# Attention with half-array score products, three units weighed whole in 32 bits, and low halves on GpSimd alone

### What is the reference?

```python
x: (2, 2048, 512) float32            # 16 heads of 64, one shared key/value head
xn = ln(x, g_norm)
q  = l2norm(xn @ Wq) * q_scale       # (b, 16, n, 64)
k, v = split(xn @ Wkv)               # one head; a null key and value are put in front
k  = l2norm(k) * k_scale
sim = 8 * q @ k.T + rel_pos_bias     # bias from a small network, by distance
attn = softmax(causal(sim))
o   = ln((attn @ v) @ Wout, g_out)
x + quantized_ternary_ffn(o)
```

### What does the change do?

The low term of the scores is computed with 64 rows for each head instead of 128, in two halves of the array addressed by their position; it leaves out the product of the two low halves. Two units are scored one after the other, with the second unit's low term directly behind the first one's, and then their two weighing slots follow. Key block 3 gets its values in 32 bits too, and the three full units that meet it (3, 19 and 31) are weighed in one 32-bit product, without a low half. GpSimd makes all the other 37 low halves, and VectorE none. The ones column moves between the high and the low values, so that a low half meets 65 columns (high values, ones). The drain on VectorE takes the first 65 columns with the null part in one operation and adds the low values in a second.

```diff
-DVE_LOW = (7, 11, 22, 27)
-POOL_LOW = tuple(k for k in range(NU) if k not in DVE_LOW)
+WHOLE_KEYS = (3,)
+WHOLE = tuple(k for k, (i, j) in enumerate(UNITS) if j in WHOLE_KEYS and j < 4 * i)
+POOL_LOW = tuple(k for k in range(NU) if k not in WHOLE)
...
+        vals_w = sb("vals_w", [P, len(WHOLE_KEYS), VW], F32)
...
+                    if t in WHOLE_KEYS:
+                        at = vals_w[:, WHOLE_KEYS.index(t), :]
+                        act.activation(at[:, 0:DH], ps[:, 7, 2 * P:2 * P + DH], ACT.Copy, scale=mask_r[:, g:g + 1]
+                                       ).then_inc(b_vw, 1)
+                        act.activation(at[:, DH:VW], mask_r[:, g:g + 1], ACT.Copy, scale=WSCALE).then_inc(b_vw, 1)
...
-                    dve.tensor_tensor(denom[:, i % 2, t0:t0 + n], acc[:, :, 2 * DH],
-                                      null_tmp[:, i % 2, t0:t0 + n, DH], ALU.add).then_inc(o_den, 1)
-                    dve.wait_ge(o_added, 3 * m + q + 6)
-                    dve.tensor_tensor(o_part[:, 0:n, :], acc[:, :, DH:2 * DH],
-                                      null_tmp[:, i % 2, t0:t0 + n, 0:DH], ALU.add).then_inc(o_low, 1)
+                    part = o_part[:, t0:t0 + n, :]
+                    dve.wait_ge(o_rec, m + 1)
+                    dve.wait_ge(o_added, 3 * m + q + 4)
+                    dve.tensor_tensor(part, acc[:, :, 0:VW], null_tmp[:, i % 2, t0:t0 + n, :], ALU.add).then_inc(o_part_in, 1)
+                    dve.wait_ge(o_part_in, 3 * m + q + 1)
+                    dve.tensor_tensor(o_sum[:, i % 2, t0:t0 + n, :], acc[:, :, VW:VS], part[:, :, 0:DH], ALU.add
+                                      ).then_inc(o_added, 1)
...
-                        if k - 2 in DVE_LOW:
-                            low_part(hp, k - 2)
...
+                def full(hp, k, start):
+
+                    i, j, c0 = unit(k)
+                    for e in range(2):
+                        last = pe.matmul(ps[:, 2 * (k % 2) + e, c0:512], kT[:, 0, j * P:(j + 1) * P],
+                                         qT[:, 2 * hp + e, 512 * i + c0:512 * i + 512], start=start, stop=not start)
+                    return last
+
+                def halves(hp, k, start):
+
+                    i, j, c0 = unit(k)
+                    for e in range(2):
+                        last = pe.matmul(ps[:, 2 * (k % 2) + e, c0:512], kT[e * DH:(e + 1) * DH, 1, j * P:(j + 1) * P],
+                                         qT[e * DH:(e + 1) * DH, 2 * hp + e, 512 * i + c0:512 * i + 512],
+                                         start=start, stop=not start, tile_position=(e * DH, 0))
+                    return last
+
+                def score_two(hp, k):
+
                     n = (b * HP + hp) * NU + k
-                    i, j, c0 = unit(k)
                     pe.wait_ge(biased, n - 1 + CB)
...
+                    full(hp, k, True)
+                    halves(hp, k, False).then_inc(scored, 1)
+                    pe.wait_ge(biased, n + CB)
+                    halves(hp, k + 1, True)
+                    full(hp, k + 1, False).then_inc(scored, 1)
...
+                    if k in WHOLE:
+                        for t in tiles:
+                            last = pe.matmul(
+                                ps[:, sum_bank(i, q), (t % SUMS) * VS:(t % SUMS) * VS + VW],
+                                probs[:, rings[0], t % 2, (t // 2) * P:(t // 2 + 1) * P],
+                                vals_w[:, WHOLE_KEYS.index(j), :], start=False, stop=False, skip_group_check=True)
+                        if q == 2:
+                            last.then_inc(pv_done, 1)
+                        return
...
+                            w = (VS, VW)[part]
                             last = pe.matmul(
-                                ps[:, sum_bank(i, q), (t % SUMS) * VS:(t % SUMS + 1) * VS],
-                                parts[:, rings[part], e, s * P:(s + 1) * P], vals[:, j, :],
+                                ps[:, sum_bank(i, q), (t % SUMS) * VS:(t % SUMS) * VS + w],
+                                parts[:, rings[part], e, s * P:(s + 1) * P], vals[:, j, 0:w],
...
-                        for k in range(NU):
-                            score(hp, k)
+                        for k in range(0, NU, 2):
+                            score_two(hp, k)
                             weigh_slot(hp, k)
+                            weigh_slot(hp, k + 1)
```

More of the change, by code:

```diff
@@ L68 @@
 LRING = 8
-WORK = 16912
+WORK = 16928
 OUT_AT = 4096
@@ L220, in build @@
         null_tmp = carve(work, 2, 8 * VW).rearrange("p u (t d) -> p u t d", t=8)
-        o_part = carve(work, SUMS, DH)
+        o_part = carve(work, 8, VW)
         o_sum = carve(work, 2, 8 * DH).rearrange("p u (t d) -> p u t d", t=8)
@@ L235, in build @@
         rinv = sb("rinv", [P, 2, H + 1], F32)
-        denom = sb("denom", [P, 2, 8], F32)
         rec = sb("rec", [P, 2, 8], F32)
@@ L328, in build @@
             "b_qn", "b_kn", "b_hi", "b_khi", "b_lo", "b_klo", "b_turned", "b_cd", "b_snd", "b_pn"))
[L329 to L332, removed]
+        tab_ld, scored, biased, expd, pv_done, summed, null_ready, o_part_in, o_added, o_rec, o_stored = (
+            sem(n) for n in ("tab_ld", "scored", "biased", "expd", "pv_done", "summed", "null_ready", "o_part_in",
+                             "o_added", "o_rec", "o_stored"))
+        low_pool, b_vh, b_vl, b_vw = (sem(n) for n in ("low_pool", "b_vh", "b_vl", "b_vw"))
         c_Td, c_yTd = ([sem(f"{n}{u}") for u in range(2)] for n in ("c_Td", "c_yTd"))
@@ L751, in store_o @@
                     m = (b * HP + hp) * NB + turn(i)
-                    act.wait_ge(o_rec, m + 1)
+                    act.wait_ge(o_rec, m + 2)
                     act.wait_ge(o_added, 3 * m + 3 + 6)
@@ L808, in _ @@
             for s, n in ((b_xn, 2), (b_qn, 2), (b_ss, 1),
-                         (b_vl, 1), (b_snd, 2), (b_rinv, 2), (biased, CB), (o_added, 6), (c_y1, 2), (c_fin, 2),
+                         (b_vl, 1), (b_snd, 2), (b_rinv, 2), (biased, CB), (o_added, 6), (o_rec, 1), (c_y1, 2), (c_fin, 2),
                          (c_zn, 2), (c_as, 2), (c_yq, 1)):
@@ L959, in ones @@
                     if t == 0:
-                        dve.tensor_scalar(vals[:, :, 2 * DH:VS].rearrange("p t o -> p (t o)"),
+                        dve.tensor_scalar(vals[:, :, DH:VW].rearrange("p t o -> p (t o)"),
                                           mask_r[:, b * NT:(b + 1) * NT], WSCALE, None, ALU.mult).then_inc(ones_set, 1)
@@ L1030, in b_values @@
                     dve.wait_ge(b_vh, g + 1 + 1)
-                    dve.scalar_tensor_tensor(out=vals[:, t, DH:2 * DH], in0=v,
+                    dve.scalar_tensor_tensor(out=vals[:, t, VW:VS], in0=v,
                                              scalar=mask_r[:, g:g + 1],
@@ L1051, in bias @@
                                              ).then_inc(biased, 1)
-                def low_part(hp, k):
-                    n = (b * HP + hp) * NU + k
-                    i, j, c0 = unit(k)
[L1056 to L1060, removed]
                 def drain(hp, i, q):
@@ L1072, in drain @@
                     acc = ps[:, sum_bank(i, q), 0:n * VS].rearrange("p (t d) -> p t d", d=VS)
-                    dve.tensor_tensor(denom[:, i % 2, t0:t0 + n], acc[:, :, 2 * DH],
-                                      null_tmp[:, i % 2, t0:t0 + n, DH], ALU.add).then_inc(o_den, 1)
-                    dve.wait_ge(o_added, 3 * m + q + 6)
-                    dve.tensor_tensor(o_part[:, 0:n, :], acc[:, :, DH:2 * DH],
-                                      null_tmp[:, i % 2, t0:t0 + n, 0:DH], ALU.add).then_inc(o_low, 1)
-                    if q == 2:
[L1079 to L1083, removed]
+                    part = o_part[:, t0:t0 + n, :]
[5 more added lines that the diff above has]
+                                      ).then_inc(o_added, 1)
+                    if q == 2:
+                        dve.reciprocal(rec[:, i % 2, :], o_part[:, :, DH]).then_inc(o_rec, 1)
                 def heads(hp, first):
@@ L1091, in heads @@
                         bias(hp, k)
-                        if k - 2 in DVE_LOW:
-                            low_part(hp, k - 2)
-                assert max(DVE_LOW) + 2 < NU
                 def attend():
@@ L1283, in batch @@
                 project = [(b_project(2), 3), (b_project(1), 3), (b_turn_v, 4), (b_project(0), 3), (b_turn_k, 5)]
-                def score(hp, k):
+                def full(hp, k, start):
[12 more added lines that the diff above has]
+                def score_two(hp, k):
                     n = (b * HP + hp) * NU + k
-                    i, j, c0 = unit(k)
                     pe.wait_ge(biased, n - 1 + CB)
[L1289 to L1295, removed]
+                    full(hp, k, True)
[3 more added lines that the diff above has]
+                    full(hp, k + 1, False).then_inc(scored, 1)
                 def weigh(hp, k, q):
@@ L1309, in weigh @@
                     pe.wait_ge(expd, n + 1)
+                    if k in WHOLE:
```

(6 more changed lines are left out.)

### What does the profiler show before the change?

One profiled execution on the slowest core, in us unless ns is written; L12 is line 12 of the kernel. 1 busy time (PEld: TensorE's weight loads), 2 busy tenths in 40 slices (PEclk: granted clock), 3 DMA queues, 4 the chain that ended last, 5 costly groups with the idle time before them and its releaser, 6 DMA issues.

```text
span 1632.4 us, 39644 instructions
## 1 busy us (share of the span) xinstructions
PE 1498.4 (92%) x13829; PEld 990.5 (61%) x13844; DVE 1288.5 (79%) x2327; ACT 1046.2 (64%) x2136; POOL 1308.3 (80%) x892
## 2 busy tenths in 40 slices
PE   4989968999999999997998995999999999999896
PEld 2445535777777777775444552777777777777342
DVE  4447866888888888894987885888888888887597
ACT  4664655878788778776112564788788788787210
POOL 4664657999999999997653664999999999999563
PEclk9999988999999999998999997999999999999899
DMA  6005863111111201201895874111111111110597
GB/s 204 1 1 110 178 117 65 40 28 40 40 27 28 52 17 37 45 10 27 168 189 133 165 157 93 28 40 40 27 40 40 27 37 43 26 28 2 125 186 155
DMA packets 225621, 114.93 MB, mean 70 GB/s; under 512 B 193201, under 2 KB 193713, under 8 KB 225457
## 3 DMA queue, kind: packets, MB, share of 16 engines
q1 hardware_dynamic: 220864, 104.42, 30.8%
q10 hardware_dynamic: 4608, 8.39, 1.5%
HBM read 58.11 MB, written 8.54 MB: 41 GB/s over the span
## 4 chain that ended last, share of the span: by engine, by line
PE 59%; issue 12%; DVE 10%; POOL 4%; DMA 4%; ACT 2%; SPq 2%; DVEq 1%; ACTq 0%; POOLq 0%
PE ps L1317 23%; PE ps L1290 11%; PE ps L1293 11%; PE ps L1259 10%; DVE work L1048 5%; POOL work L585 2%; PE ps L1356 2%; SPq L447 2%; DVE work L1076 1%; DMA work<-work 1%; DMA tab<-bias_table 1%; POOL work L602 1%; DVE denom L1073 1%; DMA tab<-in_x 1%; ACT qo L755 1%
## 5 line engine op out<-in xcount | busy, mean ns | idle before, releaser
L572 POOL TENSOR_TENSOR work<-work 128x1024 f16<-128x1024 f32 (+2 forms) x576 | 978.0, 1731 | 54.6 <-ACT work L739 51.9
L1048 DVE SCALAR_TENSOR_TENSOR work<-ps,tab 128x1024 f32<-128x1024 f32 (+3 forms) x640 | 669.0, 1060 | 167.2 <-PE ps L1293 135.9
L739 ACT ACTIVATE work<-work 128x1024 f32<-128x1024 f32 (+3 forms) x640 | 578.0, 923 | 224.9 <-DVE work L1048 220.2
L1317 PEld LDWEIGHTS ps<-vals,work 128*128 128x128 bf16 (+1 forms) x8704 | 545.3, 98 | 115.8 <-POOL work L572 2.4
L1317 PE MATMUL ps<-vals,work 128*128 128x129 f16 x8704 | 600.5, 221 | 2.0 <-POOL work L572 1.8
L1290 PE MATMUL ps<-qo,kT 128*128 128x512 f16 (+3 forms) x1280 | 345.9, 352 | 37.7 <-DVE work L1048 22.8
L1293 PE MATMUL ps<-qo,kT 128*128 128x512 f16 (+3 forms) x1280 | 343.7, 350 | 0.0
L1293 PEld LDWEIGHTS ps<-qo,kT 128*128 128x128 f16 x1280 | 123.6, 99 | 118.9 <-issue 5.5
L1356 PE MATMUL ps<-wout,work 128*128 128x512 f16 x768 | 175.4, 387 | 15.6 <-DMA work<-work 15.6
L1259 PE MATMUL ps<-wq,tab 128*128 128x512 f16 x768 | 176.7, 380 | 0.4
L1356 PEld LDWEIGHTS ps<-wout,work 128*128 128x128 f16 x768 | 76.2, 99 | 109.9 <-DMA work<-work 16.2
(11 more groups left out here) (133 smaller groups left out, 1257.8 us busy)
## 6 DMA issues: line engine op xcount, KB each, us to landing
tab<-bias_table SPq DMA_DIRECT2D x64, 512.0 KB, 4.7
tab<-in_x SPq DMA_DIRECT2D x64, 256.0 KB, 3.2
out_x<-work ACTq DMA_DIRECT2D x32, 256.0 KB, 2.4
work<-in_L_cond_Wq SPq DMA_DIRECT2D x1, 2048.0 KB, 9.5
work<-in_L_cond_Wout SPq DMA_DIRECT2D x2, 1024.0 KB, 10.3
qo<-in_L_cond_w SPq DMA_DIRECT2D x1, 1024.0 KB, 7.1
work<-work SPq DMA_TRANSPOSE x64, 4.3
qo<-in_L_cond_b SPq DMA_DIRECT2D x2, 256.0 KB, 5.4
```

The lines of the kernel that those rows point to most:

```text
L572: pool.tensor_tensor(low[:, k % LRING, :, c0:512], probs[:, r, :, c0:512], high[:, r, :, c0:512], ALU.subtract).then_inc(low_pool, 1)
L739: act.activation(probs[:, k % RING, :, c0:512], probs[:, k % RING, :, c0:512], ACT.Exp).then_inc(expd, 1)
L1048: dve.scalar_tensor_tensor(out=probs[:, k % RING, :, c0:512], in0=ps[:, 2 * (k % 2):2 * (k % 2) + 2, c0:512], scalar=SCORE, in1=tab[:, :, ...
L1317: last = pe.matmul(ps[:, sum_bank(i, q), (t % SUMS) * VS:(t % SUMS + 1) * VS], parts[:, rings[part], e, s * P:(s + 1) * P], vals[:, j, :], ...
```

### What were the times without the change?

| | |
|---|---|
| time, median of 3 | 1629.78 us |
| the profiled execution, its time and span | 1634.16 us, 1632.4 us |
| TensorE busy | 1498.4 us (92%), mean granted clock 0.973 |
| GpSimd busy | 1308.3 us (80%) |
| VectorE busy | 1288.5 us (79%) |
| ScalarE busy | 1046.2 us (64%) |
| weight loads (PEld) | 990.5 us (61%) |

### What happened to the run time?

Faster: a run takes 2.5% less time than it did.

The changed kernel takes 1590.36 us (median of 4 runs, 1584.82 to 1592.62) against 1631.68 us of the kernel before in the same runs: a ratio of 0.9751, 95% interval 0.9736 to 0.9765, about 41 us less. The profiled execution has a span of 1590.8 us.

What follows compares the result with a forecast made beforehand. The prediction took TensorE and GpSimd as joint limits, with GpSimd's low halves setting the pace after the change. It summed 1629.8 - 38 (shorter low halves) - 6 (fewer waits) = 1586 us, range 1564 to 1612 us.

Steps and rivals of the forecast that it cites:

- two engines shared the limit: Attention stages: TensorE busy 98.53 and GpSimd 97.74 of 100 us; the slower ends the kernel, so one-sided gains matter little.
- TensorE would need near 50 us of a head pair: Attention stages: with lighter scores and weighing products, TensorE takes near 50 us of a head pair of about 62.
- A score pass saved: TensorE scores: one of four 512-column passes goes, 0.21 us in each of 34 unit equivalents, 7 us a head pair.
- The sixteen weighing products: TensorE weighing: falls from 1.08 us to between 0.8 and 1.08, depending on whether weight loads allow shorter low products.
- GpSimd would get back 3.0 us a head pair and pay 0.6: GpSimd low halves: 61.1 us falls to 58.7 us a head pair, 2.4 us less, or 38 us over 16.
- the slowing came from both engines reading the same tiles: GpSimd low halves: three took 1.0 us more beside VectorE's own low half of 2.12 us, both reading the same tiles.
- a faster TensorE would win back 6 us of GpSimd's waits: GpSimd's idle 54.6 us, mostly waits for late units: a faster TensorE may give back some 6 us.
- The way to the other side: GpSimd's slow low halves have another cause: 61.1 us stays, 0.6 us a head pair is added; 1640 us. Slower: chance 0.06.

### Why was the prediction right, and which terms were off?

The prediction was 1586 us, and 1590.36 us was measured. The main cause is the one that it named: GpSimd set the pace through its low halves, and the change freed them from VectorE's. Their busy time fell from 978.0 to 934.4 us with 16 operations more, the idle time ahead of them stayed at 55 us, and the kernel got 41 us faster. Between 300 and 700 us the longest of them fell from 2918 to 1904 ns. The gain also needed TensorE's narrower low products: with 129 columns and the old scores in TensorE the low halves were as short (937.8 us), and the kernel took 1659.09 us. That the sum came within 5 us owes something to luck: the forecast took 38 us for shorter low halves, where it was 43.6, and 6 us for waits, where it was nothing.

- That two engines shared the limit, and that a gain on one alone would be worth little: half right. With TensorE's relief alone and VectorE's low halves kept, the kernel took 1630.5 us, nothing gained. With GpSimd's side alone and TensorE's scores and columns as before, it took 1659.09 us, not a small gain but a loss of 30 us: the three units of a head pair that are weighed in one 32-bit product each occupy TensorE for 1.73 us instead of 0.91 us. The prediction had no term for that; it was harmless only because the shorter low products paid for it.
- That TensorE would need near 50 us of a head pair: about right, by terms that missed in opposite ways. A score pass saved was priced at 0.21 us a unit; two units' scores went from 1.72 us (four times 0.43) to 1.51 us, 0.1 us a unit, half of that. The sixteen weighing products, put between 0.8 and 1.08 us a unit, take 1.56 us of busy time for two units, 0.78 each, below that range; by their starts they fell from 0.91 to 0.70 us a unit, so the short ones take about (1.40 - 16 x 0.057) / 16 = 0.03 us each, an estimate that leaves the long ones at 0.057 us, and are not held up to the pace of the long ones by their weight loads. With the whole units this is (1.51 + 1.40) / 2 x 34 + 3 x (1.73 - 0.70) = 52.6 us, under the 58.4 us of GpSimd's work in a head pair. With the scores alone put back as they were the time stays at 1590.48 us, so the half-array scores, the first item of the change, are worth nothing here.
- That GpSimd would get back 3.0 us a head pair and pay 0.6, 38 us over the kernel: 43.6 us measured. With the 16 added short ones at 0.61 us the conflict had cost 43.6 + 9.8 = 53.4 us, 1.1 us for each of the 48 full units that VectorE had, where 1.0 was taken.
- That the slowing came from both engines reading the same tiles: wrong in this detail. An added VectorE operation on two constant tiles, none of them GpSimd's, stretched GpSimd's operations to 2.88 us; one that read GpSimd's ring through a single input did not (1.92 us at most), nor does the bias operation, which writes 1024 columns with one input in SBUF and the other in PSUM. Here it is two SBUF inputs on VectorE that collide with GpSimd. The Trainium skill, "SBUF — State Buffer", section "Who interferes with whom", says that a VectorE instruction with two SBUF inputs contends with a GpSimd instruction that reads SBUF; the 0.72 us that GpSimd lost per such operation agrees.
- That a faster TensorE would win back 6 us of GpSimd's waits: it won none (54.6 to 55.0 us). In the steady stretch after the change the waits are for ScalarE, at the same three places of every head pair, 0.97, 0.49 and 0.30 us.
- The way to the other side, slow low halves with another cause and 1640 us, did not happen; an unused low half put back on VectorE for the three units weighed in 32 bits gave the long GpSimd operations again (up to 2893 ns), and 1690.23 us.

What stays open: the added operation with two inputs cost 96 us more than the one with one input, 34 us of it in GpSimd's operations; how much of the rest is VectorE being held, and how much the clock, which sagged in that run (0.97 to 0.98 in the attention stretches against 1.00), is not shown. It was not tried whether a VectorE operation with one input would be free at the units where the kernel before had its low halves.

### What carries over to other kernels?

When two engines are both over 97% busy in a stretch, look at the spread of one operation's durations, not only at its mean. A maximum half as long again as the median (here 2918 against 1888 ns) points to a conflict, and what runs at that moment on another engine is the first suspect, which an added copy of it, unused, can test. Work that collides can be moved to an engine outside the pair instead of being balanced between the two, but its price there must be counted: here TensorE could take three units in 32 bits at 0.8 us more each only because other products had become narrower. An engine with 20% idle time on average can have none at the one place where work is added; 48 operations of 1.21 us that slowed no operation of GpSimd still cost 38 us there.

### What did the runs show of the hardware beyond that?

The collision can starve VectorE: with TensorE's side of the change alone, one of its low halves lasted 7.55 us, while GpSimd ran its operations back to back until it had none left; where nothing holds it up the same operation takes 1.22 us. TensorE had little to do then and got a lower clock afterwards, as its rows in this run show (window, length, then PE, PEld, DVE, ACT, POOL, clock):

```profile
395.00:399.00 4.00, 0.52 (x12) 0.40 (x9) 4.00 (x1) 0.49 (x1) 4.00 (x3) 1.00 0.00 0
399.00:403.00 4.00, 1.67 (x6) 0.34 (x6) 3.46 (x4) 1.62 (x2) 0.54 (x2) 0.64 0.00 0
403.00:407.00 4.00, 4.00 (x40) 3.10 (x40) 3.17 (x3) 3.29 (x8) 2.99 (x2) 0.51 0.00 0
```

It was granted 0.51 of full speed, close to the lower level of 1.2 GHz, just when the work came back.

Two 512-column products in the two halves of the array do run side by side: four of them take 0.54 us from their start to that of the next pass (338.75 to 339.29), where four full-array ones take 0.86. But the two full-array passes ahead of them take 0.53 us instead of 0.43, and the four in halves 0.54 where two pairs side by side would take 0.43, so about 0.1 us goes at each of the two changes of shape. The Trainium skill, "TensorEngine Tiling (Array Packing)", section "Key Properties", says that changing the tiling mode drains TensorE; the trace agrees with its 0.1 us, though the rows do not show what these are made of: the weight load of the next pass, which elsewhere starts 0.2 us ahead of it, also begins only then (338.75 us).

A 32-bit product of 128 by 128 weights with 65 columns appears as two records, spaced 0.11 us apart ((462.41 - 461.07) / 12), where 16-bit products of 129 columns follow each other in 0.057 us (0.91 / 16).
